# Two mixture stages of a six-stage transformer kernel: all rows through all experts, or each expert on its gathered rows

## The chip, the core and the metric

The kernel runs on one core of a Trainium2 chip. The core has a matmul engine (TensorE, PE, with its weight loads as PEld), VectorE (DVE), ScalarE (ACT), GpSimd (POOL) and SyncE (SP), which here issues most transfers (DMAs); each has its own instruction queue, worked through in order, and they wait for one another by semaphores. PE and the engines' instructions reach SBUF (on-chip memory, 128 partitions); matmul results stand in PSUM, in eight banks of 128 x 512 f32. The metric is the time of one execution on the device in microseconds (us), lower is better.

## The reference

Input and output are 4 x 512 x 128 f32, that is 2048 tokens of width 128. Six stages follow one another, each adding to x: A and C are a mixture of 8 experts (ReLU, with biases, no token left out), B is causal attention with rotary positions, E is attention in windows of 8, and D and F are the stage this document is about: grouped attention over sequences of 4, then a mixture with a capacity. Cut to that mixture:

```python
x = _ln(hidden_after_attn, ln2_weight, ln2_bias).reshape(-1, H)       # N = 2048 rows, H = 128
probs = softmax(x @ router_weight)                                     # 8 experts
top_p, top_i = top_k(probs, 2);  top_p = top_p / top_p.sum(-1)
order = argsort(top_i.reshape(-1))                                     # by expert, tokens in order
within = arange(N * 2) - offsets[sorted_exp]                           # place in its expert's list
cap = ceil(N * 2 / 8 * 1.25)                                           # 640 slots for each expert
keep = within < cap                                                    # the rest is dropped
exp_in = padded_tokens.reshape(8, cap, H)
act = gelu(einsum('ech,ehf->ecf', exp_in, moe_w1))                     # 128 -> 512
exp_out = einsum('ecf,efh->ech', act, moe_w2)                          # 512 -> 128
moe = zeros.at[padded_ids].add(exp_out * padded_probs)
return hidden_after_attn + moe                                         # the caller adds half of it to x
```

## The kernel before

`build` writes one program for each engine by hand; every order and every wait is in it. Tokens lie in 16 tiles of 128 (`x`, `xn`, `go`: `[128, 16, 128]`), four tiles to a chunk of 512.

All four mixtures (A, C, D, F) go through one code, `moe` on PE, `experts` and `hidden` on ACT, `moe` and `experts` on DVE. It is dense: each of the 8 experts is computed for all 2048 tokens, in 4 chunks of 512 columns, and the result is multiplied by a gate that is zero where a token has not chosen the expert, or has come too late for its 640 slots. To keep precision, each operand is split into a high and a low part in the type fp32r, and each product is three matmuls (high x high, high x low, low x high). A chunk of an expert is then: `first`, 4 blocks of the hidden layer x 3 matmuls (L568 to L570), whose results ACT takes through GELU twice (L895, into f32 and into fp32r); DVE forms the low part of the hidden layer (`split_hidden`, L1115, L1117, L1120); `second`, 4 blocks x 3 matmuls (L581 to L583); and DVE multiplies by the gates and adds up (`add_up`, L1128, L1132). 8 experts x 4 chunks give 32 such chunks in a stage. PE runs `first` of the next chunk ahead of `second` of this one. DVE also splits each expert's weights (`split_weights`, L1106, L1109). SP loads weights (L435, L436) and, for each expert, the gates as a broadcast from DRAM (L441), where POOL has put them (L517).

Ahead of the mixture stand the norm (DVE L1034), the transposes of its rows (PE L541), the copies out of PSUM (ACT L864, and L866 for the high part), the low part (DVE L1050), the router's logits (PE L552), and on DVE the routing: softmax and the two best (L1056 to L1080), then each token's rank in its expert's list, by two matmuls (PE L591, L592) and a running sum over tiles (L1085 to L1094). PE starts the first chunk's `first` before the routing is done and then waits for the gates (L594). Behind it, PE transposes the sum back (L614), and DVE adds it to x and takes the statistics of the next norm; after F, SP stores x to the output (L458).

In the trace an f32 matmul whose operands are no transpose stands as two instructions; an fp32r matmul and a transpose are one each.

Of the kernel before, what the change touches and what calls it, by code (L numbers as in the profile page):

```python
# [20 lines left out]
BF16 = mybir.dt.bfloat16  # L21
ALU = mybir.AluOpType
# [3 lines left out]
P = 128  # L26
# [8 lines left out]
CAP = 640  # L35
# [13 lines left out]
CONST_COLS = dict(ident=128, before=128, ones=128, mask_qk=128, mask_kq=128, cos=T, sin=T,  # L49
                  rev=128, tile_of=16)  # L50
AUG = 32


def const_array():
# [6 lines left out]
    c["before"][:] = i[:, None] < i[None, :]  # L61
    c["ones"][:] = 1
    c["mask_qk"][:] = np.where(i[:, None] >= i[None, :], 0, -1e30)
    c["mask_kq"][:] = c["mask_qk"].T
# [8 lines left out]
    return np.concatenate([c[n] for n in CONST_COLS] + [aug], axis=1)  # L73


def build(nc, a, out, stages="ABCDEF"):
    ctx = ExitStack()
    with ctx:
# [15 lines left out]
        ident, ones = cc["ident"], cc["ones"]  # L94
# [22 lines left out]
        rt = sb("rt", [P, 12, NT, E])  # L117
        rs = sb("rs", [P, 8, NT])
        gate = sb("gate", [P, NT, E])

# [60 lines left out]
        s_rank = sem("s_rank")  # L181
# [40 lines left out]
        s_g = {n: sem("s_g_" + n) for n in ("qps", "qkv", "qk", "sum", "sc", "ex", "pv", "pr")}  # L222
        s_wn = {n: sem("s_wn_" + n) for n in ("qps", "qkv", "qk", "sum", "sc", "ex", "pv", "used", "pr")}
# [40 lines left out]
        b2rep = ytmp[:, 0, 0:C]  # L264
        aug_d = [[nc.dram_tensor(f"{v}aug{b}", (H, AUG, T), F32, kind="Internal").ap() for v in "qk"] for b in range(B)]
# [26 lines left out]
        rank_no = [sum(kinds[:r]) for r in range(len(kinds))]  # L292
# [82 lines left out]
        def _(sp):  # L375
# [4 lines left out]
            for tile, src in loads():  # L380
                sp.dma_start(tile, src).then_inc(s_in, 16)

# [40 lines left out]

            for s in stages:
                if s == "B":
                    spread_heads(sp)
                if s not in "ACDF":
                    continue
                r = moe_no[s]
                w1_d, w2_d = (a["L0_ffn_W1"], a["L0_ffn_W2"]) if s in "AC" else (a["L1_ffn_moe_w1"], a["L1_ffn_moe_w2"])  # L430
# [19 lines left out]
                for u in range(2):  # L450
                    gates(slice(E - 2 + u, E - 1 + u), u, E // 2 - 1)
            for c in range(B):
                if stages[-1] in "ACDF":

                    sp.wait_ge(s_x, 4 * (len(kinds) - 1) + c + 1)
# [8 lines left out]
        def _(pool):  # L464
# [3 lines left out]
            def rope_sums():  # L468

                pool.wait_ge(s_tail, 4 * sum(v in "ACDF" for v in stages[0:stages.index("B")]))  # L470
# [34 lines left out]

            for n in range(n0):
# [6 lines left out]
                if n in moe_after:  # L513
                    r = moe_after.index(n)

# [8 lines left out]
        def _(pe):  # L524
# [32 lines left out]
            def moe(kind, r, t):  # L557
# [30 lines left out]
                if kind == 1:  # L588
                    pe.wait_ge(s_gate, 2 * r + 1)
                    chosen = rt[:, 10].rearrange("p t e -> p (t e)")  # L590
                    mm(psum[7][:, 0:P], cc["before"], chosen, start=True, stop=True)  # L591
                    mm(psum[7][:, P:2 * P], ones, chosen, start=True, stop=True).then_inc(s_rank, 1)  # L592
                pe.wait_ge(s_gate, 2 * r + 2)
# [10 lines left out]
                if kind == 0:  # L604
                    pe.wait_ge(s_b2, 1)
                for c in range(B):
# [6 lines left out]
                    for k in range(4):  # L613
                        ins = mm(psum[4 + c % 2][:, P * k:P * k + P], accT[:, c, P * k:P * k + P], ident,  # L614
                                 start=True, stop=(kind == 1))
                        if kind == 0:
                            ins = mm(psum[4 + c % 2][:, P * k:P * k + P], gT[:], b2m[:, 4 * c + k], start=False, stop=True)
                    ins.then_inc(s_tail, 1)

# [180 lines left out]
            for s in stages:  # L800
# [5 lines left out]
                if s in "AC":  # L806
                    moe(0, moe_no[s], t)
                elif s == "B":
                    rope_attention(t)
                elif s in "DF":  # L810
                    grouped_attention(t, gqa_no[s])
                    turn(v + 1, lambda k: xn[:, k, :], lambda g: logits(1, t + 2, g))
                    moe(1, moe_no[s], t + 2)
# [564 lines left out]
```

## Time and profile before

| | |
|---|---|
| median of 3 runs | 1318.8 us (1316.88 to 1325.99) |
| the profiled execution's own time | 1318.03 us |
| its span on the core | 1316.3 us |
| busy: PE, DVE, ACT, POOL | 1137.6, 1036.5, 651.4, 110.7 us |
| chain that ended last | PE 79%, DVE 14%, ACT 3% |
| mixture of D, first expert matmul to the next norm | 720.1 to 919.5 us |
| mixture of F, first expert matmul to the end | 1119.3 to 1316.3 us |

The span is the time from the core's first to its last instruction; the execution's own time lies 1.7 us over it. Busy time is an average over six stages with different limits, so what the change is worth must be read in stages D and F. A matmul's duration in the trace is longer than the distance to the next one, since they are pipelined: time is counted by that distance.

### The profile page before, as it was taken

Reading aid. Unit: us, or ns where it says so; the run is one execution under the profiler, and the core shown is the slowest. Engines: PE = TensorE matmul, PEld = TensorE weight load, DVE = VectorE, ACT = ScalarE, POOL = GpSimd, SP = SyncE. Lnnn points to the kernel's source line nnn. Section 1 sums busy time; section 2 is a strip of 40 time slices with the busy share of each in tenths; the row PEclk is TensorE's granted clock in tenths of the full one; section 3 lists DMA queues with packets and bytes.
Section 4 is the critical chain, followed back from the end, with each engine's and each line's share of the span. In section 5 each row is a group of like instructions: output and inputs, shape, how many; then the busy total and the mean of one; then the engine's idle time right before and its main releaser. Section 6 shows DMA issues by size and latency. Waiting matters only on the chain.

```text
span 1316.3 us, 17653 instructions
## 1 busy us (share of the span) xinstructions
PE 1137.6 (86%) x5473; PEld 882.0 (67%) x5473; DVE 1036.5 (79%) x2444; ACT 651.4 (49%) x1221; POOL 110.7 (8%) x125
## 2 busy tenths in 40 slices
PE   5999997699999799999457899996895357899997
PEld 4788886366666688888437688885445337688886
DVE  6788887588886688888886788888749876788887
ACT  3677773066656477777003566662101102566663
POOL 1000002333322100000201000001000201000000
PEclk9999998699999799999777899999997787799999
DMA  4312120332311122211000222220000000221201
GB/s 129 117 64 76 65 96 1 104 102 84 97 50 49 39 92 69 74 52 61 1 0 0 98 80 64 80 64 1 0 0 0 1 0 1 98 80 64 80 33 32
DMA packets 42679, 72.39 MB, mean 55 GB/s; under 512 B 4116, under 2 KB 26040, under 8 KB 38520
## 3 DMA queue, kind: packets, MB, share of 16 engines
q1 hardware_dynamic: 42488, 71.35, 16.7%
q8 instruction: 32, 0.52, 0.2%
q0 software_dynamic: 128, 0.26, 0.1%
q14 instruction: 31, 0.25, 0.1%
HBM read 63.99 MB, written 9.70 MB: 56 GB/s over the span
## 4 chain that ended last, share of the span: by engine, by line
PE 79%; DVE 14%; ACT 3%; issue 2%; SPq 1%; DMA 1%; POOL 0%; ACTq 0%; DVEq 0%
PE psum_all L581 9%; PE psum_all L583 9%; PE psum_all L582 9%; PE psum_all L568 9%; PE psum_all L570 9%; PE psum_all L569 9%; PE psum_all L670 3%; PE psum_all L778 3%; PE psum_all L690 3%; PE psum_all L658 3%; DVE small L1008 2%; PE psum_all L552 2%; PE psum_all L541 2%; PE psum_all L756 2%; PE psum_all L788 2%
## 5 line engine op out<-in xcount | busy, mean ns | idle before, releaser
L1117 DVE TENSOR_TENSOR bigr<-big,bigr 128x512 fp32r<-128x512 f32 x384 | 241.9, 685 | 0.0
L893 ACT ACTIVATE big<-psum_all,b1T 128x512 f32<-128x512 f32 x256 | 179.6, 702 | 84.8 <-PE psum_all L570 84.7
L895 ACT ACTIVATE big<-psum_all 128x512 f32<-128x512 f32 x256 | 159.1, 621 | 119.4 <-PE psum_all L570 119.2
L581 PE MATMUL psum_all<-bigr,w2h 128*128 128x512 f32 x512 | 202.7, 396 | 8.4 <-DVE bigr L1120 8.4
L568 PE MATMUL psum_all<-xTh,w1h 128*128 128x512 f32 x512 | 207.2, 405 | 0.0
L570 PE MATMUL psum_all<-xTh,w1l 128*128 128x512 f32 x512 | 205.9, 402 | 0.0
L569 PE MATMUL psum_all<-xTl,w1h 128*128 128x512 f32 x512 | 205.9, 402 | 0.0
L583 PE MATMUL psum_all<-bigr,w2l 128*128 128x512 f32 x512 | 200.3, 391 | 0.0
L582 PE MATMUL psum_all<-bigr,w2h 128*128 128x512 f32 x512 | 200.2, 391 | 0.0
L1115 DVE CAST bigr<-big 128x512 fp32r<-128x512 f32 x128 | 54.7, 428 | 114.0 <-ACT big L893 58.0
L893 ACT ACTIVATE bigr<-psum_all,b1T 128x512 fp32r<-128x512 f32 x192 | 133.8, 697 | 0.0
L1186 DVE CUSTOM_DVE_ANT_0 masked<-psum_all,mask_row 128x512 bf16<-128x512 f32 (+3 forms) x256 | 113.1, 487 | 24.4 <-PE psum_all L670 24.1
L581 PEld LDWEIGHTS psum_all<-bigr,w2h 128*128 128x128 f32 x512 | 96.8, 189 | 38.1 <-DVE bigr L1120 10.5
L918 ACT ACTIVATE big<-psum_all 128x512 f32<-128x512 f32 (+1 forms) x192 | 89.1, 531 | 67.2 <-PE psum_all L658 66.4
L895 ACT ACTIVATE bigr<-psum_all 128x512 fp32r<-128x512 f32 x192 | 118.3, 616 | 0.0
L570 PEld LDWEIGHTS psum_all<-xTh,w1l 128*128 128x128 f32 x512 | 100.1, 196 | 21.5
L569 PEld LDWEIGHTS psum_all<-xTl,w1h 128*128 128x128 f32 x512 | 100.2, 196 | 20.9
L568 PEld LDWEIGHTS psum_all<-xTh,w1h 128*128 128x128 f32 x512 | 100.1, 196 | 21.0
L583 PEld LDWEIGHTS psum_all<-bigr,w2l 128*128 128x128 f32 x512 | 96.4, 188 | 20.7
L582 PEld LDWEIGHTS psum_all<-bigr,w2h 128*128 128x128 f32 x512 | 96.7, 189 | 18.6
L512 POOL TENSOR_TENSOR rstd<-veps,mhalf 128x8 f32<-128x8 f32 x20 | 34.9, 1745 | 803.2 <-DVE veps L1015 803.2
L1128 DVE TENSOR_TENSOR big<-psum_all,big 128x512 f32<-128x512 f32 x128 | 87.8, 686 | 8.7 <-PE psum_all L583 8.7
(212 smaller groups left out, 1585.5 us busy)
## 6 DMA issues: line engine op xcount, KB each, us to landing
big<-gates SPq DMA_DIRECT2D x32, 1024.0 KB, 4.7
w<-in_L_ffn_W_dram SPq DMA_DIRECT2D x32, 256.0 KB, 3.2
w<-in_L_ffn_moe_w_dram SPq DMA_DIRECT2D x32, 256.0 KB, 3.1
bigr<-qaug SPq DMA_DIRECT2D x16, 256.0 KB, 2.9
qaug<-xTh SPq DMA_DIRECT2D x6, 256.0 KB, 3.1
kaug<-xTh SPq DMA_DIRECT2D x6, 256.0 KB, 3.0
bigr<-kaug SPq DMA_DIRECT2D x24, 64.0 KB, 2.4
qaug<-xTl SPq DMA_DIRECT2D x6, 256.0 KB, 3.1
```

The lines of the kernel that those rows point to most:

```text
L568: mm(psum[h][:], w1h[:, u, hs], xTh[:, c], start=True, stop=False)
L569: mm(psum[h][:], w1h[:, u, hs], xTl[:, c], start=False, stop=False)
L570: mm(psum[h][:], w1l[:, u, hs], xTh[:, c], start=False, stop=True).then_inc(s_hps, 1)
L581: mm(y, w2h[:, u, h], hh[:, v, h], start=(h == 0), stop=False)
L582: mm(y, w2h[:, u, h], hl[:, v, h], start=False, stop=False)
L583: ins = mm(y, w2l[:, u, h], hh[:, v, h], start=False, stop=(h == HB - 1))
L893: act_of = lambda dst: A(dst, psum[h][:], ACT.Relu, bias=bias)
L895: act_of = lambda dst: A(dst, psum[h][:], ACT.Gelu)
L918: A(pT[:, n % 2, at:at + w], psum[3 + m % 3][:, 0:w], ACT.Exp, scale=SCALE).then_inc(s_p, 1)
L1117: tt(hl[:, v, h], hid[:, v, h], hh[:, v, h].bitcast(F32), ALU.subtract).then_inc(s_hpart, 1)
L1128: tt(ytmp[:, m % 2], psum[4 + m % 2][:], gbc[:, u, c], ALU.mult).then_inc(s_ytmp, 1)
L1186: V.tensor_tensor_reduce(masked[:, k % 2, 0:w], psum[k % 3][:, 0:w], mask_row[:, T - w:T], 1.0, -3.0e38, ALU.add, ALU.max, mrow[n_ % 2][:, ...
```

## The change

Stages D and F get a mixture of their own, `chosen_experts`, on all five engines; A and C keep the dense one, B and E are not touched. In it each expert computes its 640 slots alone, in 5 blocks of 128 rows, worked in two halves of 3 and 2 blocks:

- **Tables.** After the choice of experts PE counts (`upto`, `tiles_before`), and DVE forms, for each slot of each expert, the token that fills it (`place`: 5 f32 matmuls of 129 columns into PSUM, a comparison and a count on DVE). The results are row numbers, `take_at` and, with an empty slot pointed at a spare row, `put_at`.
- **Rows.** SP stores the normed rows and the gates to DRAM (`rows_d`, 136 numbers a row), and x plus half the attention's result to `sums_d`. POOL fetches each block with an indirect DMA (`gather`), and adds each block of results to `sums_d` with another (`scatter`, `compute_op=ALU.add`). An expert's scatters wait until those of the expert before have landed. At the stage's end SP loads x from `sums_d`, and at the program's end copies it to the output.
- **Layers.** PE transposes the fetched rows (`turn_rows`), ACT applies the norm's weights, and DVE forms the low part. The first layer has three fp32r matmuls a block as before, with 384 and 256 columns; GELU is taken once, into f32; the second layer is one f32 matmul for each 128 x 128 block, with no split of `w2` or of the hidden layer. DVE's `evict` multiplies by the gate.
- **Order.** In its loop PE turns the next expert's rows behind this expert's first layer and ahead of its second.

The diff, cut to what the loop does:

```diff
+                def gather(e):
+                    k, u = E * m + e, (E * m + e) % 3
+                    pool.wait_ge(s_idx, k + 1)
+                    if k >= 3:
+                        pool.wait_ge(s_ye, 2 * (k - 2))
+                    for h, (b0, nb) in enumerate(HALVES):
+                        for i in range(b0, b0 + nb):
+                            pool.indirect_dma_start(xg[u][:, i], None, rows_d,
+                                                    bass.IndirectOffsetOnAxis(take_at[:, e, i:i + 1], 0)).then_inc(s_xg[u][h], 16)
...
+                    if e == 0:
+                        pool.wait_ge(s_m0, 16 * B * (m + 1))
+                    elif k:
+                        pool.wait_ge(s_sum, 16 * SB * k)
+                    for h, (b0, nb) in enumerate(HALVES):
+                        pool.wait_ge(s_ye, 2 * k + h + 1)
+                        for i in range(b0, b0 + nb):
+                            pool.indirect_dma_start(sums_d, bass.IndirectOffsetOnAxis(put_at[:, e, i:i + 1], 0),
+                                                    ey[u][:, i], None, compute_op=ALU.add).then_inc(s_sum, 16)
+
+                pool.wait_ge(s_rows, 16 * (B + 1) * (m + 1))
+                for e in range(3):
+                    gather(e)
+                for e in range(E):
+                    scatter(e)
+                    if e + 3 < E:
+                        gather(e + 3)
...
+                        mm(o, w1h[:, u, fs], xs_high[:, at], start=True, stop=False)
+                        mm(o, w1h[:, u, fs], xs_low[:, at], start=False, stop=False)
+                        mm(o, w1l[:, u, fs], xs_high[:, at], start=False, stop=True).then_inc(s_fps, 1)
...
+                            ins = mm(psum[5 + h][:, P * i:P * i + P], ehid[:, j, P * (b0 + i):P * (b0 + i) + P], w2[:, u, j],
+                                     start=(j == 0), stop=(j == HB - 1))
...
+                for e in range(3):
+                    for h in range(2):
+                        place(e, h)
+                turn_rows(0)
+                for e in range(E):
+                    first(e, 0)
+                    first(e, 1)
+                    if e + 3 < E:
+                        place(e + 3, 0)
+                    if e + 1 < E:
+                        turn_rows(e + 1)
+                    second(e, 0)
+                    if e + 3 < E:
+                        place(e + 3, 1)
+                    second(e, 1)
...
+                for e in range(E):
+                    if e:
+                        evict(e - 1, 1)
+                    if e + 2 < E:
+                        split_first(e + 2)
+                    if e + 3 < E:
+                        place(e + 3, 0)
+                    if e + 1 < E:
+                        low(e + 1)
+                    evict(e, 0)
+                    if e + 3 < E:
+                        place(e + 3, 1)
+                evict(E - 1, 1)
+                if not last_stage:
+                    for c in range(B):
+                        dve.wait_ge(s_back[c], 16 * (m + 1))
+                        stats(x, c)
```

On PE, at the entry of stage D's mixture (L541 and L552, later L673 and L684, are the transposes and logits ahead of it), the program had before:

```order
L541 MATMUL psum_all<-constants,xn 128x128 x4
L552 MATMUL psum_all<-wr,xT 128x8 x8
L568 MATMUL psum_all<-xTh,w1h 128x512
L569 MATMUL psum_all<-xTl,w1h 128x512
L570 MATMUL psum_all<-xTh,w1l 128x512
```

and has now (L798 and L800 count, L753 is `place` of three experts, L765 `turn_rows`, L779 the first layer):

```order
L673 MATMUL psum_all<-constants,xn 128x128 x4
L684 MATMUL psum_all<-wr,xT 128x8 x8
L798 MATMUL psum_all<-slot_constants,rt 128x128
L800 MATMUL psum_all<-big,slot_constants 128x1
L753 MATMUL psum_all<-big 128x129 x15
L765 MATMUL psum_all<-constants,big 128x128 x5
L779 MATMUL psum_all<-xTh,w1h 128x384
L780 MATMUL psum_all<-xTl,w1h 128x384
L781 MATMUL psum_all<-xTh,w1l 128x384
```

The first expert matmul has moved behind the routing, the tables of three experts and the turn of the first rows. Between the first layers of two experts PE now has, with the next expert's `turn_rows` in front of the second layer (L792):

```order
L781 MATMUL psum_all<-xTh,w1l 128x256
L753 MATMUL psum_all<-big 128x129 x3
L765 MATMUL psum_all<-constants,big 128x128 x5
L792 MATMUL psum_all<-w,big 128x128 x12
L753 MATMUL psum_all<-big 128x129 x2
L792 MATMUL psum_all<-w,big 128x128 x8
L779 MATMUL psum_all<-xTh,w1h 128x384
```

On POOL, the queue of stages D and E before (L512 is the power that ends a norm's statistics, L517 the store of the gates):

```order
L512 TENSOR_TENSOR rstd<-veps,mhalf 128x8 x6
L517 DMA gates<-gT 16x8x128
L518 MEMSET big 128x2048
L512 TENSOR_TENSOR rstd<-veps,mhalf 128x8 x8
L517 DMA gates<-gT 16x8x128
```

and now (L612 gather, L624 scatter, first rows of stage D; the last two rows come three times more in the stage, and the last scatters stand as one row of 15):

```order
L641 TENSOR_TENSOR rstd<-veps,mhalf 128x8 x6
L612 DMA big<-rows,take_at 128x136 x15
L624 DMA sums<-big,put_at 2688x128 x5
L612 DMA big<-rows,take_at 128x136 x5
L624 DMA sums<-big,put_at 2688x128 x5
L612 DMA big<-rows,take_at 128x136 x5
```

In place of one transfer in a stage POOL's queue has 80: 15 gathers, then 5 scatters and 5 gathers in turn.

## Rows read from the trace of the kernel before

**Rows 1.** The page's part 1: busy time, share of the span, instructions

```profile
PE 1137.6 (86%) x5473; PEld 882.0 (67%) x5473; DVE 1036.5 (79%) x2444; ACT 651.4 (49%) x1221; POOL 110.7 (8%) x125
```

**Rows 2.** Windows of D, F: us, busy by engine, PEclk, DMA share, GB/s

```profile
720.10:731.00 10.90, 6.45 (x19) 4.57 (x19) 8.97 (x36) 5.13 (x9) 0.00 (x0) 0.66 0.00 0
731.00:736.00 5.00, 5.00 (x13) 3.94 (x13) 2.63 (x5) 3.25 (x7) 2.40 (x2) 0.50 0.24 56
736.00:906.90 170.90, 169.10 (x746) 139.65 (x745) 142.36 (x245) 107.03 (x212) 0.00 (x0) 1.00 0.22 73
...
1135.30:1306.10 170.80, 169.00 (x745) 139.58 (x745) 142.34 (x245) 107.00 (x212) 0.00 (x0) 1.00 0.19 66
```

**Rows 3.** Windows of PE alone: us, busy (instructions), PEclk, DMA share, GB/s

```profile
1020.00:1026.00 6.00, 5.97 (x54) 1.00 0.00 0
...
712.00:720.00 8.00, 7.97 (x39) 0.50 0.00 0
```

**Rows 4.** Timeline of PE, two starts of a chunk: start, duration, line

```profile
1290.60 0.39 PE L568 MATMUL psum_all<-xTh,w1h 128*128 128x512 f32 x1
...
1296.04 0.39 PE L568 MATMUL psum_all<-xTh,w1h 128*128 128x512 f32 x1
```

**Rows 5.** Timeline of PE: f32 matmuls, then transposes (start, duration, line)

```profile
1020.45 5.52 PE L788 MATMUL psum_all<-constants,big 128*128 128x128 f32 x48
...
713.32 1.09 PE L541 MATMUL psum_all<-constants,xn 128*128 128x128 f32 x4
```

**Rows 6.** Groups of DVE by form: xcount, busy us, mean ns, idle before

```profile
L1106 DVE CAST w1h<-w 128x512 fp32r<-128x512 f32 x32 | 13.5, 422 | 0.2
...
L1109 DVE TENSOR_TENSOR w1l<-w,w1h 128x512 fp32r<-128x512 f32 x32 | 22.1, 692 | 1.1
...
L1273 DVE TENSOR_TENSOR big<-psum_all,b1qkv 128x384 f32<-128x384 f32 x16 | 8.9, 558 | 4.5 <-PE psum_all L771 3.8
...
L1252 DVE TENSOR_TENSOR big<-big 128x1024 f32<-128x1024 f32 x2 | 2.5, 1225 | 0.1
...
L1073 DVE TENSOR_TENSOR rs<-rs 128x16 f32<-128x16 f32 x4 | 0.7, 175 | 0.1
```

**Rows 7.** Groups of ACT by form

```profile
L895 ACT ACTIVATE big<-psum_all 128x512 f32<-128x512 f32 x256 | 159.1, 621 | 119.4 <-PE psum_all L570 119.2
...
L918 ACT ACTIVATE big<-psum_all 128x256 f32<-128x256 f32 x64 | 21.1, 386 | 10.3 <-PE psum_all L658 10.3
```

**Rows 8.** Timeline of D's entry: routing on DVE

```profile
720.32 0.29 DVE L1056 COPY rt<-psum_all 128x128 f32<-128x128 f32 x1 [1.24 <-PE psum_all L552]
...
726.63 0.29 DVE L1076 TENSOR_TENSOR rt<-rt 128x128 f32<-128x128 f32 x1
```

**Rows 9.** Groups of POOL by form

```profile
L512 POOL TENSOR_TENSOR rstd<-veps,mhalf 128x8 f32<-128x8 f32 x20 | 34.9, 1745 | 803.2 <-DVE veps L1015 803.2
...
L517 POOL DMA_DIRECT2D gates<-gT x4 | 2.4, 608 | 86.7 <-ACT gT L875 86.7
```

**Rows 10.** DMA issues: count, KB each, median us to landing

```profile
w<-in_L_ffn_moe_w_dram SPq DMA_DIRECT2D x32, 256.0 KB, 3.1
...
out_dram<-x SPq DMA_DIRECT2D x4, 256.0 KB, 2.3
...
gates<-gT POOLq DMA_DIRECT2D x4, 64.0 KB, 2.0
```

**Rows 11.** Timeline of the two stages' ends

```profile
906.76 0.40 PE L583 MATMUL psum_all<-bigr,w2l 128*128 128x512 f32 x1
...
909.98 0.87 DVE L1008 BATCH_NORM_STATS2 small<-x 128x6 f32<-128x128 f32 x4
...
910.88 0.38 DVE L1011 BATCH_NORM_AGGREGATE mv<-small 128x2 f32<-128x6 f32 x4
...
919.47 4.18 DVE L1034 TENSOR_SCALAR xn<-x,mv,rstd 128x128 f32<-128x128 f32 x16
...
1309.27 4.73 SPq L458 DMA_DIRECT2D out_dram<-x  x4
```

More of the change, by code:

```diff
@@ L93, in build @@
             at += w
-        ident, ones = cc["ident"], cc["ones"]
+        ident = cc["ident"]
+        slot_const = sb("slot_constants", [P, sum(SLOT_COLS.values())])
+        sc, at = {}, 0
+        for n, w in SLOT_COLS.items():
+            sc[n] = slot_const[:, at:at + w]
+            at += w
         small = sb("small", [P, NT, 6])
@@ L291, in build @@
         kinds = [int(s in "DF") for s in stages if s in "ACDF"]
-        rank_no = [sum(kinds[:r]) for r in range(len(kinds))]
+        dense_no = {s: sum(v in "AC" for v in stages[0:k]) for k, s in enumerate(stages)}
         def loads():
@@ L468, in rope_sums @@
             def rope_sums():
-                pool.wait_ge(s_tail, 4 * sum(v in "ACDF" for v in stages[0:stages.index("B")]))
+                pool.wait_ge(s_tail, 4 * dense_no["B"])
                 for slot in kbd:
@@ L513, in _ @@
                 if n in moe_after:
-                    r = moe_after.index(n)
+                    s = [v for v in stages if v in "ACDF"][moe_after.index(n)]
+                    if s in "DF":
+                        chosen_experts(s)
+                        continue
+                    r = dense_no[s]
                     pool.wait_ge(s_gT, r + 1)
@@ L587, in moe @@
                 first(0, 0)
[L588 to L593, printed above, removed]
+                pe.wait_ge(s_gate, 2 * no + 2)
                 nc.tensor.transpose(psum[7][:, 0:P], gate[:].rearrange("p t e -> p (t e)"), ident).then_inc(s_gTp, 1)
@@ L867, in turned, with softmax, chosen_experts, rows @@
                     ins.then_inc(s_xT, 1)
-            def experts(kind, r):
-                act.wait_ge(s_soft, r + 1)
+            def softmax(no):
+                act.wait_ge(s_soft, no + 1)
                 A(rt[:, 1], rt[:, 0], ACT.Exp).then_inc(s_exp, 1)
-                hidden(kind, r, 0, 0)
+            def chosen_experts(m):
+                def rows(e):
+                    k = E * m + e
+                    for h, (b0, nb) in enumerate(HALVES):
+                        act.wait_ge(s_gt, 2 * k + h + 1)
+                        at = slice(P * b0, P * (b0 + nb))
+                        affine = dict(scale=lnw[:, 2:3], bias=lnw[:, 3:4])
+                        A(xs_high[:, at], psum[3 + h][:, 0:P * nb], ACT.Identity, **affine)
+                        A(xs_raw[:, at], psum[3 + h][:, 0:P * nb], ACT.Identity, **affine).then_inc(s_gx, 1)
+                rows(0)
+                for e in range(E):
+                    for h, (b0, nb) in enumerate(HALVES):
+                        for j in range(HB):
+                            n = 2 * HB * (E * m + e) + HB * h + j
+                            act.wait_ge(s_fps, n + 1)
+                            A(ehid[:, j, P * b0:P * (b0 + nb)], psum[n % 3][:, 0:P * nb], ACT.Gelu).then_inc(s_hid, 1)
+                    if e + 1 < E:
+                        rows(e + 1)
+            def experts(r):
+                hidden(r, 0, 0)
                 act.wait_ge(s_gTp, r + 1)
@@ L953, in _ @@
                     turned(t + 1, "plain")
-                    turned(t + 2, 2, split=True)
-                    experts(1, moe_no[s])
+                    turned(t + 2, 2)
+                    softmax(moe_no[s])
+                    chosen_experts(q)
                 else:
```

302 lines of the change are left out of this document (241 added, 61 removed).

## The prediction

> **What bounds the kernel now.** I read the page's busy times first: PE 1137.6 of 1316.3 us, DVE 79%, POOL 8% [rows 1]. The windows come next, since the change touches two stages only. In D the first matmul of an expert starts at 720.1; up to 731.0 PE works 6.45 of 10.9 us, because it has run ahead of the routing and waits for the gates; then it runs 5 us at half the clock (1.2 GHz, PEclk 0.50), and from 736.0 to 906.9 it is busy for 169.1 of 170.9 us at the full 2.4 GHz. F is the same to 0.1 us, 399.2 us later [rows 2]. So in these stages PE is the limit, and nothing else comes near it. Two chunk starts lie 5.44 us apart, which is 24 matmuls of 512 columns at 0.227 us [rows 4]; 32 chunks are 174.1 us. With 12.5 us lost at the entry that gives the 186.7 us up to the last second-layer matmul at 906.76. The next norm starts at 919.47, and F's stores are issued from 1309.27 with the end at 1316.3 [rows 11].
>
> **What the change removes.** All 174.1 us of dense chunks in each stage, and PE's L614. DVE's work on the hidden layer goes with them, which was covered by PE.
>
> **What PE gets in its place.** The distance of an f32 instruction of 128 columns is 5.52/48 = 0.115 us at full clock [rows 3, 5]; such a matmul stands as two instructions, 0.23 us. From 0.115 at the narrow end and 0.227 at 512 columns [rows 4, 5] I take 0.115 us for an fp32r matmul of 256 columns and 0.171 for 384. An expert's first layer is then 12 x 0.171 + 12 x 0.115 = 3.43 us, its second 20 x 0.23 = 4.6, `place` 5 x 0.23 = 1.15 (five experts in the loop), and the turn of 5 blocks 0.65 at full clock, from 1.09/4 = 0.27 us a block at half clock [rows 5]. Eight experts: 8 x 8.03 + 5 x 1.15 + 7 x 0.65 = 74.6 us. That is 9.8 us an expert while `place` runs, 8.7 after.
>
> **DVE and ACT in an expert.** DVE: weights 0.42 + 0.69, `place` twice a read of PSUM and a reduction (0.56 at 384 columns, 0.42 at 256) and six small ones at 0.175, the low part 0.98, `evict` 0.98; with handovers 6.6 us [rows 6]. ACT: 8 GELUs between 0.39 and 0.62, 3.6 us, and 4 copies, 1.8 [rows 7]. Both fit into 9.8. The rows are turned before the second layer, whose 4.6 us cover the two ACT copies and the low part (about 2.7 us) that the next first layer waits for; behind it these would be bare, once an expert. I price that order at nothing.
>
> **The entry.** This is what the change adds bare, for PE's first expert matmul now stands behind all of it. Routing as before: the choice at 726.9, from the start at 720.32 [rows 8], the gates, two more operations, at 727.7. Counting, two matmuls and two copies: 728.8. Tables, two of 640 columns (between 0.42 and 1.23 us [rows 6]) and five small: 2.8 us, 731.6. `place` of expert 0: PE 10 instructions at half clock, 2.3 us, DVE and handovers 3.3: 737.2, when POOL may begin. The tables of the other experts, 903 columns, 1.1; `place` of experts 1 and 2, PE and DVE in turn, 4.3 each: 746.9. Turn, ACT's copies, the low part: 2.6. The first expert matmul comes at about 749.5 instead of 720.1. The first 3.4 us of PE's work then run at half clock, as before [rows 2], so they take 3.4 more.
>
> PE alone would be done at 749.5 + 74.6 + 3.4 + 3 for handovers = 830.5.
>
> **POOL.** In the loop it has 10 indirect DMAs an expert. No row has one. Nearest is its direct DMA of 128 rows of 512 bytes, 0.61 us on the engine; from above I take its dearest small operation, 1.745 us [rows 9]. An indirect one has as many rows, and reads an address for each, so I expect about twice the direct one, 1.25 us, near the middle of the two. That is 12.5 us an expert against PE's 9.8, so POOL becomes the limit, by a little. The first scatter can start when expert 0's first half has left the second layer, at 761.5 (749.5, first layer 6.9 at half clock, the rest 5.1). From there 65 issues stand in its queue, the 80 of the stage without the 15 gathers ahead of it. 65 x 1.25 = 81.3, and 2 us of waits: the last issue ends at 845. Three row buffers let PE run behind POOL evenly, without a wait of its own that adds. The wait for the scatters of the expert before costs nothing while 5 gathers (6 us) lie between; a POOL transfer lands after 2.0 us [rows 10].
>
> **The exit.** D: 2.5 us to land (2.0, and more for the addition), 0.5 + 3.1 to load x again [rows 10], statistics 4 x 1.3 [rows 11], 0.3: the next norm at 856.6, instead of 919.47, a gain of 62.9. F: last issue at 845 + 399.2 = 1244.2, 2.5 to land, then four copies from DRAM to DRAM, 1.5 to issue and 4 to land (the stores of before land in 2.3 [rows 10]; this is an estimate, for 1 MB both ways): 1252.2 instead of 1316.3, a gain of 64.1. The extra constants load behind all that the start waits for, and I price them at nothing; what hides them is the first norm.
>
> Sum: 127.0 us off the profiled execution's 1318.0 us, which stands 0.8 under the median: 1191 us; I say **1191**.
>
> **A rule against it.** Between 712 and 720 PE is busy 7.97 of 8 us with transposes and logits, at PEclk 0.50 [rows 3], so being busy does not by itself give the full clock. The Trainium skill, "TensorE: Matmul & The Clock Gate", section "HAM oscillation — how this bites in real kernels", says that waits between bursts of matmuls bring the clock back to half, once for each burst; its Part 4 says that transposes don't count as busy in the same way. The row agrees with the second. By the first, each expert here would start cold. What that would give is the second rival.
>
> **Rivals.**
> *PE stays the limit:* an issue costs 1.0 us or less. Last issue 833, 12 to 13 us earlier in each stage: 1167 us. For it speaks the 0.61 of the direct one. 0.18.
> *Half clock through the experts:* PE waits a little for rows in each expert, the clock falls, and 74.6 us become 149. PE ends at 905 and the last issue at 907, where hardly a gain is left: D breaks even at 919.47 - 11.6 = 907.9. 1315 us. Against it: f32 matmuls without gaps hold 1.00 [rows 3], and a PE that slows has no gaps left to slow it. 0.10, some of it only halfway.
> *Slower: POOL's issues.* The one mechanism that ends on the other side: an indirect DMA, above all one that adds, costs more on POOL than 2.2 us, (907.9 - 763.5)/65. At 2.6 the last issue is at 932.5, some 24 us lost in each stage: 1366 us. Against it: three and a half times the direct DMA at least. For it: no row shows an indirect one, and the 1.745 us for 8 columns show how dear a small thing can be on POOL [rows 9]. 0.12.
> *DVE keeps POOL out:* if POOL's issues stand still while DVE works, 6.6 us an expert are added to 12.5, over 6.5 experts 43 us in each stage: 1277 us. No row shows POOL's issues beside DVE. The Trainium skill, "SBUF — State Buffer", section "SBUF: two separate sides", has the rule: in certain operations DVE holds the port by which GpSimd writes descriptors. 0.05.
>
> **How the numbers follow.** My forecast has 0.55, with its own range from 1172 (1.05 us an issue) to 1265: at 1.745 an issue the last ends at 877, which is 1255, and 5 us more in each entry. With PE as the limit and an entry shorter by 5 us it goes down to 1150. Range 1150 to 1265, 0.73 and the milder part of the others. A measurement tells about 1% from no change; within it lies most of the half clock rival. Faster by over 1%: 0.55 + 0.18 + 0.05 + 0.04 = 0.82. Within 1%: 0.07. Slower: 0.11.
>
> **What would show it.** The first 384-column matmul of D near 749.5; 8.7 to 9.8 us of PE busy in an expert at PEclk 1.00; POOL's mean for gather and scatter, 1.25 expected, and no idle time of POOL from the first scatter to the last; PE waiting for a DMA into the gathered rows in the later experts; from the last scatter to the next norm 11.6 us. The prediction is wrong if POOL's mean is over 1.75 or PE's clock is near 0.5 there, or if something in the loop waits for a landing that I cover with gathers.

## The result, and the profile after

| | before | after |
|---|---|---|
| median (lowest to highest) | 1317.8 us (1316.2 to 1326.0) | 1250.4 us (1242.7 to 1252.2) |
| ratio, 95% interval | | 0.947 (0.941 to 0.952) |
| span of the profiled execution | 1316.3 us | 1248.6 us |
| forecast | | 1191 us, range 1150 to 1265 |

The kernel is 67 us faster, where 127 were forecast. The page's part 1 after the change, to be read against [rows 1]:

```profile
PE 973.3 (78%) x5135; PEld 771.5 (62%) x5135; DVE 820.7 (66%) x2163; ACT 507.6 (41%) x955; POOL 309.6 (25%) x281
```

PE lost 164 us of work and the kernel 67: something else sets the end now. POOL has 199 us more than before, and its two new groups are 204 us (line, engine, operation, count; busy us, mean ns; idle us ahead of them and what ended it):

```profile
L624 POOL DMA_INDIRECT sums<-big,put_at x80 | 126.0, 1575 | 43.2 <-issue 21.9 <-DVE big L1359 13.3 <-DMA sums<-big,put_at 8.0
L612 POOL DMA_INDIRECT big<-rows,take_at x80 | 78.1, 976 | 78.0 <-issue 50.2 <-DVEq L1346 27.2 <-DVE big L1359 0.6
```

A write with addition (L624, `scatter`) holds POOL for 1.575 us, a gather (L612) for 0.976. The timeline of POOL in stage D shows the order and the gaps (start, duration, operation, idle time ahead of it and what ended it):

```profile
742.82 1.27 POOL L612 DMA_INDIRECT big<-rows,take_at  x1 [27.22 <-DVEq L1346]
...
768.18 1.64 POOL L624 DMA_INDIRECT sums<-big,put_at  x1 [6.25 <-DVE big L1359]
...
782.75 0.94 POOL L612 DMA_INDIRECT big<-rows,take_at  x1 [0.30 <-issue]
784.00 1.62 POOL L624 DMA_INDIRECT sums<-big,put_at  x1 [0.30 <-issue]
...
858.25 1.55 POOL L624 DMA_INDIRECT sums<-big,put_at  x1 [1.89 <-DMA sums<-big,put_at]
...
869.30 1.55 POOL L624 DMA_INDIRECT sums<-big,put_at  x1 [2.07 <-DMA sums<-big,put_at]
...
876.72 1.55 POOL L624 DMA_INDIRECT sums<-big,put_at  x1 [0.30 <-issue]
```

Each issue is followed by 0.30 us in which POOL waits for nothing that the profile shows. So a gather costs about 1.27 us of POOL's time and a write with addition 1.87. From 768.18 on POOL goes through 65 issues with no other pause than that, except for two waits for a landing (1.89 and 2.07 us), and ends at 878.27. PE now waits for POOL's rows, 39.4 us over both stages:

```profile
L765 PE MATMUL psum_all<-constants,big 128*128 128x128 f32 x80 | 16.6, 326 | 39.5 <-DMA big<-rows,take_at 39.4
```

and its windows in D (us, busy with instructions, PEclk, DMA share, GB/s) have none of the even look of [rows 2]. First in stretches of 10 us:

```profile
770.00:780.00 10.00, 10.00 (x83) 1.00 0.53 88
780.00:790.00 10.00, 4.05 (x27) 0.84 0.89 81
790.00:800.00 10.00, 10.00 (x67) 0.82 0.60 66
800.00:810.00 10.00, 5.24 (x28) 0.69 0.70 75
```

and in stretches of 1 us around one wait for rows:

```profile
783.00:784.00 1.00, 0.00 (x0) 1.00 1.06 44
...
787.00:788.00 1.00, 0.00 (x0) 0.50 0.14 16
...
792.00:793.00 1.00, 1.00 (x7) 0.50 0.47 55
...
794.00:795.00 1.00, 1.00 (x11) 1.00 0.33 37
```

PE stops at 782.1, works for 0.55 us at 785.4 and goes on at 788.6. The clock has fallen to 0.50 (1.2 GHz) by 787 and is back at 1.00 (2.4 GHz) at 794.

The ends of the two stages, as in [rows 11]:

```profile
713.77 4.19 DVE L1250 TENSOR_SCALAR xn<-big,mv,rstd 128x128 f32<-128x128 f32 x16
...
754.28 0.66 PE L779 MATMUL psum_all<-xTh,w1h 128*128 128x384 f32 x1 [1.58 <-DVE xTl L1352]
...
882.86 0.87 DVE L1224 BATCH_NORM_STATS2 small<-x 128x6 f32<-128x128 f32 x4 [17.18 <-DMA x<-sums]
...
887.99 4.18 DVE L1250 TENSOR_SCALAR xn<-x,mv,rstd 128x128 f32<-128x128 f32 x16
...
1075.71 4.18 DVE L1250 TENSOR_SCALAR xn<-big,mv,rstd 128x128 f32<-128x128 f32 x16
1130.30 1.62 POOL L624 DMA_INDIRECT sums<-big,put_at  x1 [6.42 <-DVE big L1359]
...
1238.78 1.55 POOL L624 DMA_INDIRECT sums<-big,put_at  x1 [0.30 <-issue]
1242.07 2.48 SPq L547 DMA_DIRECT2D out_dram<-sums  x4
```

I measure a stage from its last norm. In the kernel before, the norms of D's and F's mixture started at 707.77 and 1107.03 (the first norm behind D at 919.47 is in [rows 11]):

```profile
707.77 4.19 DVE L1034 TENSOR_SCALAR xn<-big,mv,rstd 128x128 f32<-128x128 f32 x16
...
1107.03 4.18 DVE L1034 TENSOR_SCALAR xn<-big,mv,rstd 128x128 f32<-128x128 f32 x16
```

D took 211.7 us from there and takes 174.2 (887.99 - 713.77), a gain of 37.5. F took 209.3 to the end and takes 172.9, a gain of 36.4. 6.0 us are given back ahead of D, whose norm starts at 713.77 instead of 707.77. 37.5 + 36.4 - 6.0 is 67.9; stage E takes 0.2 back, and the spans are 67.7 us apart.

### The profile page after: what moved, and what is told of

Same layout as the page of the kernel before. It is cut to its first block, busy times and chain, and to the rows that moved or that the text cites. A ratio compares the mean times of both kernels' runs of the same rounds, so it can differ in the third digit from the quotient of the medians.

```text
span 1248.6 us, 15867 instructions
## 1 busy us (share of the span) xinstructions
PE 973.3 (78%) x5135; PEld 771.5 (62%) x5135; DVE 820.7 (66%) x2163; ACT 507.6 (41%) x955; POOL 309.6 (25%) x281
## 4 chain that ended last, share of the span: by engine, by line
PE 59%; DVE 16%; POOL 11%; issue 6%; DMA 3%; ACT 3%; SPq 1%; POOLq 0%; DVEq 0%; ACTq 0%
POOL sums L624 8%; PE psum_all L713 5%; PE psum_all L714 5%; PE psum_all L715 5%; PE psum_all L700 5%; PE psum_all L702 4%; PE psum_all L701 4%; PE psum_all L975 4%; PE psum_all L867 3%; POOL big L612 3%; PE psum_all L887 3%; PE psum_all L855 3%; DVE small L1224 2%; PE psum_all L673 2%; PE psum_all L684 2%
## 5 line engine op out<-in xcount | busy, mean ns | idle before, releaser
L624 POOL DMA_INDIRECT sums<-big,put_at x80 | 126.0, 1575 | 43.2 <-issue 21.9
L1414 DVE TENSOR_TENSOR bigr<-big,bigr 128x512 fp32r<-128x512 f32 x192 | 120.8, 684 | 0.0
L713 PE MATMUL psum_all<-bigr,w2h 128*128 128x512 f32 x256 | 103.5, 404 | 4.9 <-DVE bigr L1417 4.9
L700 PE MATMUL psum_all<-xTh,w1h 128*128 128x512 f32 x256 | 103.2, 403 | 0.0
L701 PE MATMUL psum_all<-xTl,w1h 128*128 128x512 f32 x256 | 102.8, 402 | 0.0
L702 PE MATMUL psum_all<-xTh,w1l 128*128 128x512 f32 x256 | 102.8, 401 | 0.0
L715 PE MATMUL psum_all<-bigr,w2l 128*128 128x512 f32 x256 | 101.3, 396 | 0.0
L714 PE MATMUL psum_all<-bigr,w2h 128*128 128x512 f32 x256 | 101.3, 396 | 0.0
L612 POOL DMA_INDIRECT big<-rows,take_at x80 | 78.1, 976 | 78.0 <-issue 50.2
L792 PE MATMUL psum_all<-w,big 128*128 128x128 f32 x640 | 95.8, 320 | 0.0
L792 PEld LDWEIGHTS psum_all<-w,big 128*128 128x128 f32 x640 | 94.2, 236 | 0.0
L713 PEld LDWEIGHTS psum_all<-bigr,w2h 128*128 128x128 f32 x256 | 48.9, 191 | 23.9 <-issue 6.5
L673 PE MATMUL psum_all<-constants,xn 128*128 128x128 f32 x96 | 24.8, 421 | 47.9 <-DVE xn L1250 45.7
```

Of the source, the lines that this page charges most:

```text
L612: pool.indirect_dma_start(xg[u][:, i], None, rows_d, bass.IndirectOffsetOnAxis(take_at[:, e, i:i + 1], 0)).then_inc(s_xg[u][h], 16)
L624: pool.indirect_dma_start(sums_d, bass.IndirectOffsetOnAxis(put_at[:, e, i:i + 1], 0), ey[u][:, i], None, compute_op=ALU.add).then_inc(s_s ...
L700: mm(psum[h][:], w1h[:, u, hs], xTh[:, c], start=True, stop=False)
L701: mm(psum[h][:], w1h[:, u, hs], xTl[:, c], start=False, stop=False)
L702: mm(psum[h][:], w1l[:, u, hs], xTh[:, c], start=False, stop=True).then_inc(s_hps, 1)
L713: mm(y, w2h[:, u, h], hh[:, v, h], start=(h == 0), stop=False)
```

## Experiments

The theory after the reading: in D and F POOL works through a fixed list of issues from the first write to the last, and that list sets the end; the size that I had wrong is the write with addition. The rivals: writing by index costs that much with or without the addition; something else (PE, DVE, the clock) is nearly as late; DVE holds POOL up. All times are medians; ratios are to the kernel before, run beside them.

| run | us | ratio, 95% interval |
|---|---|---|
| the changed kernel | 1250.4 | 0.947 (0.941 to 0.952) |
| plain writes | 1197.8 | 0.912 (0.906 to 0.917) |
| no indexed writes | 1156.8 | 0.879 (0.874 to 0.884) |
| rows turned behind the second layer | 1245.1 | 0.946 (0.943 to 0.949) |
| both of the last two | 1187.1 | 0.901 (0.897 to 0.906) |
| fourth row buffer | 1248.5 | 0.946 (0.943 to 0.949) |
| write of 64 columns | 1246.8 | 0.949 (0.945 to 0.953) |
| write of 64 rows | 1239.8 | 0.937, one execution |
| two areas | 1214.2 | 0.922 (0.918 to 0.925) |
| two areas, fourth buffer | 1210.9 | 0.919 (0.917 to 0.921) |
| the same, no wait for landings | 1204.0 | 0.911 (0.907 to 0.915) |

### Plain writes

```diff
-                                                    ey[u][:, i], None, compute_op=ALU.add).then_inc(s_sum, 16)
+                                                    ey[u][:, i], None).then_inc(s_sum, 16)
```

> The changed kernel with its 80 indexed writes into the sums done as plain writes, without the addition; what is left out is the adding, so rows of the sums hold only the last result written. In the changed kernel a write with addition holds GpSimd for 1.56 us and a gather for 0.95 us, each with 0.30 us behind it. Theory 'the addition is what costs': a write falls to 0.95 + 0.30 us, 40 x 0.62 = 25 us a stage go, and the run takes about 1200 us. Rival 'writing by index costs, with or without the addition': a write stays at 1.5 us and the time within 1% of 1250. Second rival, 'GpSimd is not what sets the end': the write falls to 0.95 us and the time still stays within 1% of 1250.

Measured 1197.8 us. POOL's groups in its trace:

```profile
L624 POOL DMA_INDIRECT sums<-big,put_at x80 | 79.9, 998 | 45.0 <-issue 22.6 <-DVE big L1359 22.4
L612 POOL DMA_INDIRECT big<-rows,take_at x80 | 78.2, 977 | 78.1 <-issue 50.6 <-DVEq L1346 27.2 <-DVE big L1359 0.3
```

and two of its norms in D, ahead of the mixture and behind it:

```profile
706.52 4.18 DVE L1250 TENSOR_SCALAR xn<-big,mv,rstd 128x128 f32<-128x128 f32 x16
...
856.75 4.18 DVE L1250 TENSOR_SCALAR xn<-x,mv,rstd 128x128 f32<-128x128 f32 x16
```

A plain write costs what a gather costs: the addition is 0.58 us of each write. D takes 150.2 us from norm to norm, 24.0 less than with the addition, where 40 x 0.58 is 23.1. F is 21.0 us shorter, and the rest of the 53 us is a norm of D that starts 7.3 us earlier than in the changed kernel's profiled execution, to which I come back. What is taken from POOL's list comes off the end, so the first theory holds and both rivals on the writes fall. Of the 22.4 us in which POOL now waits for DVE's results 11.6 stand ahead of the two first writes, as before; the other 10.9 stand near the stages' ends, so PE and DVE are not far behind POOL there.

### No indexed writes, with the new and the old order on PE

```diff
-                    scatter(e)
...
+                    sp.wait_ge(s_ye, 2 * k + 2)
+                    sp.dma_start(parts_d[e], ey[e % 2].rearrange("p i c -> p (i c)")).then_inc(s_put[e % 2], 16)
```

> The changed kernel with the 80 indexed writes taken off GpSimd: the sync queue stores each expert's 640 results in one plain transfer into an array of their own, and the adding of them into the sums is left out. Theory 'GpSimd's issues set the end of both stages': the last first-layer matmul no longer waits for gathered rows, TensorE alone sets the stage (its loop alone is done 14 x 2 us sooner in my count), each stage loses about 40 us and the run takes about 1170 us (1155 to 1185). Rival 'DVE and TensorE are nearly as late': each stage loses under 15 us, 1220 to 1250.

The old order moves two calls:

```diff
-                    if e + 1 < E:
-                        turn_rows(e + 1)
                     second(e, 0)
...
                     second(e, 1)
+                    if e + 1 < E:
+                        turn_rows(e + 1)
...
                         evict(e - 1, 1)
+                        low(e)
...
-                    if e + 1 < E:
-                        low(e + 1)
```

> The changed kernel with one part of the change undone: the next expert's rows are turned behind this expert's second layer, and their low part is subtracted at the start of the next round on DVE, as before. Theory 'GpSimd sets the pace': the order on TensorE moves nothing that sets the end, the time stays within 1% of 1250, perhaps 3 us more at each stage's end. Rival 'TensorE sets the pace': DVE's subtraction and copy of the first rows stand bare between two experts, about 2.7 us x 7 x 2 = 38 us more, 1288 us.

> Both edits together: no indexed writes (the adding into the sums is left out, as in the run without them) and the rows turned behind the second layer. If TensorE sets the pace once GpSimd is relieved, the old order costs what it could not cost beside GpSimd: about 2.7 us bare for each of 7 experts and both stages, 38 us over the run without indexed writes, about 1205 us. If instead DVE's queue already covers it, the two runs without indexed writes agree within 1%.

Without indexed writes 1156.8 us, where 1170 was expected. Its D, between the same two norms, and PE in it:

```profile
704.81 4.18 DVE L1261 TENSOR_SCALAR xn<-big,mv,rstd 128x128 f32<-128x128 f32 x16
...
834.61 4.18 DVE L1261 TENSOR_SCALAR xn<-x,mv,rstd 128x128 f32<-128x128 f32 x16
```

```profile
788.42 0.42 PE L790 MATMUL psum_all<-xTh,w1h 128*128 128x384 f32 x1
...
798.19 0.42 PE L790 MATMUL psum_all<-xTh,w1h 128*128 128x384 f32 x1
...
819.27 4.63 PE L803 MATMUL psum_all<-w,big 128*128 128x128 f32 x40
```

and PE's windows:

```profile
774.00:784.00 10.00, 10.00 (x83) 1.00 0.92 130
...
814.00:822.00 8.00, 8.00 (x65) 1.00 0.11 41
```

D takes 129.8 us, 44.4 less than in the changed kernel, and PE is the limit: from one expert's first matmul to the next are 9.77 us, at full clock and without a gap. With the rows turned behind the second layer, the time is the same to 0.4% while POOL writes (1245.1 against 1250.4), and 30 us longer once it doesn't (1187.1 against 1156.8), 2.2 us for each of 14 turns, where I had expected 2.7 and 38 in all. The wait of the first layer shows it, in the run with both edits, against 3.1 us in the run without the writes. It is 1.74 or 1.75 us ahead of seven of D's eight experts; the profile names nothing that ends it, and that PE waits there for the turned rows and their low part is concluded from the order:

```profile
L790 PE MATMUL psum_all<-xTh,w1h 128*128 128x384 f32 (+1 forms) x128 | 44.8, 350 | 27.6 <-issue 26.0 <-DVE xTl L1363 1.6
```

So this part of the change is worth nothing here, since POOL's list covers it, and 2.6% in a kernel whose POOL is relieved.

### A fourth buffer of rows

`NX` is 4.

```diff
-                for e in range(3):
+                for e in range(NX):
                     gather(e)
...
+                    if e == 0:
+                        place(3, 0)
+                        place(3, 1)
```

> The changed kernel with a fourth buffer of gathered rows, so that expert 3 is placed and its rows gathered in the 6.3 us in which GpSimd stands idle ahead of the first indexed write; every later gather is one expert earlier too. Theory 'GpSimd works through a fixed list without a pause, so work moved into its idle time comes off the end': 5 gathers x 1.25 = 6.2 us a stage less, and PE's waits for gathered rows shrink; 1238 us. Rival 'TensorE's late rows are what matters, and the list is not the limit': either nothing (1250) or much more than 6 us a stage (under 1225).

Measured 1248.5 us, which can't be told from 1250.4: the forecast of 12 us missed. Its POOL in F, where the norm starts within 0.4 us of where it did:

```profile
1126.97 1.14 POOL L615 DMA_INDIRECT big<-rows,take_at  x1 [2.73 <-DVEq L1352]
...
1133.49 1.62 POOL L627 DMA_INDIRECT sums<-big,put_at  x1 [0.31 <-issue]
...
1208.03 1.56 POOL L627 DMA_INDIRECT sums<-big,put_at  x1 [2.10 <-DMA sums<-big,put_at]
...
1218.89 1.55 POOL L627 DMA_INDIRECT sums<-big,put_at  x1 [1.88 <-DMA sums<-big,put_at]
...
1229.82 1.56 POOL L627 DMA_INDIRECT sums<-big,put_at  x1 [1.95 <-DMA sums<-big,put_at]
```

Of the 6.4 us of idle time, 2.7 stay, now ahead of gather 3, whose row numbers come late; and the last writes stand next to each other one expert earlier, so that a third wait for a landing comes in. 3.7 won and 1.8 lost is about 2 us a stage. That fits a list that sets the end here as well, whose pauses I had priced wrongly.

### What a write with addition goes by

```diff
-                            pool.indirect_dma_start(sums_d, bass.IndirectOffsetOnAxis(put_at[:, e, i:i + 1], 0),
-                                                    ey[u][:, i], None, compute_op=ALU.add).then_inc(s_sum, 16)
+                            pool.indirect_dma_start(half_d, bass.IndirectOffsetOnAxis(put_at[:, e, i:i + 1], 0),
+                                                    ey[u][:, i, 0:C // 2], None, compute_op=ALU.add).then_inc(s_sum, 16)
```

> The changed kernel with each indexed write with addition cut from 128 to 64 of its 128 columns, into an array of that width; what is left out is that the sums get nothing added. It asks what the 1.56 us of such a write go by. If by rows (128 descriptors of whatever length), a write stays at 1.56 us and the run within 1% of 1250. If by bytes or elements, it falls towards 1.25 us, 40 x 0.3 = 12 us a stage, 1226 us.

```diff
-                            pool.indirect_dma_start(sums_d, bass.IndirectOffsetOnAxis(put_at[:, e, i:i + 1], 0),
-                                                    ey[u][:, i], None, compute_op=ALU.add).then_inc(s_sum, 16)
+                            pool.indirect_dma_start(sums_d, bass.IndirectOffsetOnAxis(put_at[0:P // 2, e, i:i + 1], 0),
+                                                    ey[u][0:P // 2, i], None, compute_op=ALU.add).then_inc(s_sum, 16)
```

> The changed kernel with each indexed write with addition given 64 of its 128 rows, all 128 columns; what is left out is the adding of the other half. The run with half the columns kept 1.58 us a write, so it goes by rows or is fixed. By rows: 1.56 falls to about 0.8 us or, with a fixed part as large as in half of a plain write, 1.0 us, GpSimd's stage loses 40 x 0.55 to 0.75 = 22 to 30 us until TensorE limits, and the run takes 1190 to 1206 us. Fixed per instruction: 1.56 us stays and the time is 1250.

The groups, first with 64 of 128 columns, then with 64 of 128 rows:

```profile
L625 POOL DMA_INDIRECT half<-big,put_at x80 | 126.1, 1576 | 41.0 <-issue 22.6 <-DVE big L1360 11.4 <-DMA half<-big,put_at 7.1
```

```profile
L624 POOL DMA_INDIRECT sums<-big,put_at x80 | 114.5, 1431 | 41.7 <-issue 21.9 <-DVE big L1359 12.8 <-DMA sums<-big,put_at 6.9
```

Half the columns change nothing. Half the rows take 0.144 us off 1.575. If the time grows evenly with the rows, which two points can't show, that is about 0.0023 us a row and 1.29 us for the instruction as such. Of my two expectations for the rows neither came. The run has one execution, so I read it by stages: D is 6.2 us shorter than in the changed kernel and F 7.4, where 40 x 0.144 is 5.8. Fewer rows in an issue save little. That fewer issues would save more follows from this, but no run issued fewer, and what the 1.29 us consist of wasn't tried.

### A version that does without the addition

A token has two experts, so its two results can go to two places. This version computes the whole reference (were a token's two gates exactly equal, its two writes would meet in one place, which it does not guard against):

```diff
+                    seq(V.tensor_reduce(largest[:, 0], g[:, :, C:C + E], X, ALU.max))
+                    seq(tt(largest[:, 1], g[:, :, C + e], largest[:, 0], ALU.is_lt))
+                    seq(V.scalar_tensor_tensor(out=put_at[:, e], in0=largest[:, 1], scalar=float(AREA), in1=put_first[:, e],
+                                               op0=ALU.mult, op1=ALU.add))
...
+                    seq(tt(x[:, ks], x[:, ks], xn[:, ks], ALU.add))
+                    seq(tt(x[:, ks], x[:, ks], go[:, ks], ALU.add))
```

> A version that computes the reference without the addition in the indexed writes: a token's first and second choice are written plainly into two areas (zero-filled during stage A), which of the two is found on DVE by comparing the gate with the largest gate of the gathered row; x stays in SBUF, and both areas are loaded and added at the stage's exit. The run with plain writes took 1198 us; exits grow by 4 more loads and 8 additions of about 0.7 us in D and by loads, additions and a store from SBUF in place of a DRAM to DRAM copy in F, about 5 and 6 us: 1209 us. Rival: the three small DVE steps per expert (about 1 us with their waits) delay the evictions that the writes wait for, 8 us a stage more, 1225 us.

> Two areas and the fourth buffer together. If GpSimd's list still sets the end, the fourth buffer is worth its 6.2 us a stage again: about 1197 us. If TensorE or DVE has become the limit at 12.5 us an expert, less than half of it: above 1203.

Measured 1214.2 and 1210.9, 5 us over the first forecast and 14 over the second. The exits cost more than I gave them, in F of the second 15.8 us from the last issue to the end at 1208.9, where the changed kernel has 8.3:

```profile
1192.11 0.97 POOL L625 DMA_INDIRECT chosen<-big,put_at  x1 [0.30 <-issue]
```

But they are not what puts the first over its forecast. Against the run with plain writes its exits are 7.0 us longer in D and 7.6 in F, while the way from the norm to the last issue is 2.6 and 6.0 us shorter, for a reason that was not tried; D and F together are 6 us longer, where I had given 11. The other 9.7 us between the two profiled executions lie outside: D's norm starts 6.9 us later, and the way from D's end to F's norm takes 2.7 more.

The fourth buffer is worth nothing that can be told. These are D's two norms with two areas (L1254), then with the fourth buffer too (L1260):

```profile
713.43 4.18 DVE L1254 TENSOR_SCALAR xn<-big,mv,rstd 128x128 f32<-128x128 f32 x16
...
868.01 4.19 DVE L1254 TENSOR_SCALAR xn<-x,mv,rstd 128x128 f32<-128x128 f32 x16
```

```profile
710.48 4.18 DVE L1260 TENSOR_SCALAR xn<-big,mv,rstd 128x128 f32<-128x128 f32 x16
...
865.10 4.18 DVE L1260 TENSOR_SCALAR xn<-x,mv,rstd 128x128 f32<-128x128 f32 x16
```

D takes 154.6 us in both, F 153.5 and 153.8. The 3 us between the medians are as much as D's norm is earlier in the second's profiled execution. POOL's pause of 4.1 us ahead of the first write becomes one of 2.6 ahead of gather 3, and a third wait for a landing, of 1.5 us, comes in.

The wait that is left between experts guards only the spare rows; the last version gives each expert its own and drops it:

```diff
-                    if k:
-                        pool.wait_ge(s_sum, 16 * SB * k)
...
-        AREA = B * T + CAP
+        AREA = B * T + E * CAP
```

> Two areas and the fourth buffer, and an expert's empty slots get rows of their own in the areas, so that no write needs the landing of the expert before it (two counts by parity guard the result tiles alone). In the run before this, three such waits stood in each stage, 1.53 us idle each where an issue has 0.30. Theory 'GpSimd's list sets the end': 3 x 1.23 x 2 = 7.4 us less, 1211 to 1203.5 us. Rival: the exits hide it, or DVE waits for landings instead, under 2 us.

Measured 1204.0 us against 1203.5 expected. D and F take 151.3 and 149.5 us, 7.6 less together than with the waits, where 7.4 were expected. The kernel is now 46 us below the changed one and 9% below the one before:

```profile
L624 POOL DMA_INDIRECT chosen<-big,put_at x80 | 79.0, 987 | 24.4 <-issue 23.8 <-DVE big L1374 0.6
...
L771 PE MATMUL psum_all<-constants,big 128*128 128x128 f32 x80 | 13.8, 300 | 5.9 <-DMA big<-rows,take_at 5.9
```

Ahead of its writes POOL is now idle for little but the 0.30 us behind each issue; 2.6 us stay ahead of gather 3 in each stage. PE still waits 5.9 us for rows, against 39.4. This is the fastest kernel of the study that does the whole work. In the changed kernel, where the writes add, the wait has to stay: by the Trainium skill, "DMA: Bandwidth & Descriptors", section "Rules for kernel authors", an accumulating transfer reads its destination and writes it later, and another write to the same bytes in between is lost. No run here shows that loss. With plain writes to rows that no two transfers share there is nothing of the kind to guard.

## Why the prediction was right and wrong

It said the right mechanism, PE giving way to POOL's list, and a gain of 127 us where 67 came. The step that failed is one term of the sum: "about twice the direct one, 1.25 us", for each of the 65 issues. A write with addition takes 1.87 us with the gap behind it. The time still fell into the range because its upper end allowed 1.745 us an issue; the list took 110.1/65 = 1.69. (The low end of the forecast's own range, 1172 us at 1.05 us an issue, does not follow from its terms, which give 1191 - 2 x 65 x 0.20 = 1165.) In order:

- **Entry.** Forecast 749.5 for the first expert matmul, measured 754.28, which is 748.3 without the 6.0 us by which D's norm is later here. The first write was forecast at 761.5, 53.7 us behind the norm, and came 54.4 us (D) and 54.6 us (F) behind it. Right to about 1 us.
- **PE's work.** Forecast 9.8 us an expert at full clock; the run without indexed writes shows 9.77. It ends PE's part at 823.90, with a norm at 704.81 and so at 826.9 in the time of the kernel before; 830.5 was forecast, so right to 4 us. DVE and ACT fit, as forecast: in one such 9.77 us (774.00 to 783.77) they are busy for 5.70 and 5.45. Turning the rows early covers 2.2 us an expert there, where about 2.7 was forecast. But in the changed kernel itself PE is not at 1.00: after a wait for rows of about 6 us with 0.55 us of work in it the clock is at 0.50, and stays there for some 6 us. This is the rule that I had weighed (the Trainium skill, "TensorE: Matmul & The Clock Gate", section "HAM oscillation — how this bites in real kernels": waits between bursts of matmuls bring the clock back to half, once for each), and the trace agrees with it: the clock is at 0.50 again by 804 and by 821, each time behind a wait for rows. My price of it was wrong, not the mechanism: PE slows only after it has waited for POOL, so the slow stretch lies where POOL's list sets the end anyway, and 1315 us did not come. With PE busy throughout, in the run without indexed writes, the clock stays at 1.00.
- **Gather.** Forecast 1.25, measured 1.27. That is right by luck: the instruction takes 0.976 us and not 1.25, and the 0.30 us behind each issue were not in the forecast, which expected no idle time of POOL. The two errors cancel.
- **Write with addition.** Forecast 1.25, measured 1.575 + 0.30 = 1.87: 40 x 0.62 = 25 us in each stage. This is the miss, 0.33 us of it the instruction and 0.30 the gap. With plain writes the kernel takes 1197.8 us, 7 from the forecast. The addition was named only among what could make POOL dearer than 2.2 us, not as a term of its own.
- **Waits for landings.** "Costs nothing while 5 gathers lie between" held for the experts that have gathers between their writes. Behind the last gathers two waits came, in D 1.89 and 2.07 with 0.30 of each being the usual gap, 3.4 us where I had 2.
- **Exit.** D: from the last issue's end at 878.27 to the norm at 887.99 is 9.7 us, forecast 11.6. F: from 1240.33 to 1248.6 is 8.3, forecast 8.0.
- **Sum.** D gained 37.5 and not 62.9. First write 0.7 later, list 26.6 longer (110.1 us against 83.5), exit 1.9 shorter: 25.4. F gained 36.4 and not 64.1: 0.9, 26.5 and 0.3 make 27.7. With the 6.0 us ahead of D that is 59.1 us, all that lies between 127.0 and 67.9.
- **The 6 us ahead of D.** No instruction there is changed, and I had priced nothing. The same code ahead of D brought this norm at 706.5 with plain writes, at 704.8 without indexed writes, and with the fourth buffer at

```profile
714.07 4.18 DVE L1256 TENSOR_SCALAR xn<-big,mv,rstd 128x128 f32<-128x128 f32 x16
```

  It moves by up to 9 us from execution to execution, so the 6 us are not the change's. The traces show TensorE's clock in it. 2.6 of the 6.0 us lie in D's own attention, and most of them in these 32 matmuls, before and in the changed kernel:

```profile
655.73 7.74 PE L739 MATMUL psum_all<-gqT,xT 128*128 128x256 f32 x32 [0.93 <-ACT xT L864]
```

```profile
659.48 9.74 PE L936 MATMUL psum_all<-gqT,xT 128*128 128x256 f32 x32 [0.87 <-ACT xT L1061]
```

  The granted clock over them is 1.00 before and 0.77 in the changed kernel, and 1.00, with 7.74 us again, in the run with the rows turned behind the second layer, whose code up to here is the same. The other 3.4 us lie in A to C: in the first 30 us behind C's norm the clock is 0.60, 0.67 and 0.88 by tens before and 0.51, 0.63 and 0.83 in the changed kernel. Why it rises later in one execution than in another stays open.
- **The rivals.** PE as the limit (1167) was priced 10 us above the run without indexed writes, which leaves PE as the limit and takes 1156.8, but whose exits also have no indexed writes to wait for; POOL's issues are not under 1.0 us. POOL above 2.2 us an issue did not come. DVE keeping POOL out: the write at 876.72 takes 1.55 us while DVE is idle (17.18 us ahead of 882.86), as much as the one at 775.79 with DVE busy for 1.45 of its 1.55 us, and plain writes take 0.998 beside the same work. A few are longer, the write at 817.38 the most, with 1.84 us while DVE's cast of weights starts at 817.33; all that is over 1.57 in D, apart from the first write behind a gather, is 0.4 us, where the rival put 43. That rival falls.

## What to carry to other kernels

When an engine that only issued a few transfers becomes the one that feeds a loop, price each kind of issue apart, with the gap behind it, and count them: here 40 writes with addition a stage at 1.87 us decided, and a gather at 1.27 did not. A destination that two writes share costs twice, by the addition and by the waits that guard it; two places and one sum at the end were 46 us cheaper together. And an order that hides a latency on one engine is worth its price only where that engine is the limit: the same two moved calls were worth nothing in one kernel and 30 us in the other.

## What the runs showed of the hardware

- An indexed write with addition holds GpSimd for 1.575 us, a plain one for 0.998, a gather for 0.976, each for 128 rows of 512 or 544 bytes, and 0.30 us lie behind each. For the write with addition the columns don't count and the rows little: half the columns 1.576, half the rows 1.431.
- A load of 256 KB of the two stages' weights took 4.8 us to land in the changed kernel (median of 32), where it took 3.1 before [rows 10]. In the runs above it took 3.4 to 5.3, also 4.4 without indexed writes; what makes it longer was not tried:

```profile
w<-in_L_ffn_moe_w_dram SPq DMA_DIRECT2D x32, 256.0 KB, 4.8
```

- TensorE's clock fell from 2.4 to 1.2 GHz by 787 us, behind a wait for rows with 0.55 us of work in it, and was back at 794 after PE had gone on working at 788.6; the same came again behind the next wait, with 0.50 in the profile from 804. It cost nothing: in D POOL never waited for a result behind its first write.
